# An expert block's gate and up products with the weights standing in TensorE's array, copied there by VectorE

## The chip, the cores and the metric

The kernel runs on one core of a Trainium2 chip. The metric is the device time of one execution in microseconds; lower is better. The time before is the median of three runs.

## What is computed

A layer on 4 x 1024 tokens of width 256, in fp32. After a layer norm, the output is the input plus a windowed attention (16 heads of 16, window 128) plus a mixture of experts. The part that the change touches is the routed experts:

```python
affinity = sigmoid(hidden @ router_w)                  # 64 experts
top_scores, top_idx = top_k(affinity, 8)
top_w = top_scores / (sum(top_scores) + 1e-9)
gate_out = einsum('bsh,ehi->bsei', hidden, expert_gate_k)   # h = 256, i = 128
up_out   = einsum('bsh,ehi->bsei', hidden, expert_up_k)
expert_act = silu(gate_out) * up_out
routed = einsum('bsei,eih->bsh', expert_act * router_mask[..., None], expert_down_k)
```

Only the 8 chosen experts of a token have a share (`router_mask`) that is not zero, so the kernel computes those alone.

## The kernel before

Five stages follow each other, each an own block of programs for the engines: `project` (norm, q, k, v, router), `route` (every token gets a slot in the list of its expert; shared expert), `experts`, `attend`, `merge`. The change lies in `experts` (lines 807 to 1040) alone.

The slots of all experts are padded to blocks of 128, 320 blocks in all (`NB_ROUTED`). One block is one expert's work on 128 tokens. A step handles 16 blocks (`XR`); step 0 and the last step (`LAST`, number 19) are written out, the others are a hardware loop (`every`, L851). The engines run freely and are held together by semaphores. For block r:

- GpSimd (POOL) gathers the 128 token rows of 320 words (256 of x, 64 shares of experts) from DRAM into `xb`, a ring of 16, with one indirect DMA (L898). Before the gather of block r + 16 it waits until `a_sb` of block r is written (`act_ready`, L896), since the share of the expert is read from `xb` there.
- SyncE (SP) issues, block by block in one queue: the store of block r's result rows (L864, after `ys_ready`), then the weights of block r + 8 (L479, after `y_ready`, in `load_weights`), 384 KB per expert, a DMA under a condition that moves data only if the block begins a new expert. The rings are `ys` with 4 places (`YR`) and `wb` with 8 (`WR`). Every 8 blocks it reads 8 table words into registers (L873, `fields`). In the last four steps it also loads attention's first stacks (L871).
- TensorE (PE): `turn_x` transposes the rows, two 128x128 transposes (L918); `gate_up` multiplies with the transposed x standing in the array and the 256 columns of gate and up moving, for both halves of the contraction (L926); `turn_a` transposes the product `a_sb` (L932); `down` multiplies it with the down projection, 256 columns moving (L939). The profile shows two records for each fp32 product, with a weight load each, and one for each transpose. The order in a step's iteration r is `turn_a(r+1)`, `down(r)`, `turn_x(r+4)`, `gate_up(r+3)`.
- ScalarE (ACT) copies the transposed x out of PSUM (L973) and takes silu of the gate half (L981).
- VectorE (DVE) in iteration r: `take_y(r)` copies the result to `ys` (L1021; it waits for the store of block r - 4 to have landed, L1019), `copy_a(r+2)` copies the transposed product (L1014), `product(r+3)` multiplies silu(gate), up and the expert's share, a column of `xb` whose number is in a register (L1005).

An expert's place in `wb` and its number come from a packed table: `fields` loads words into the engine's registers at the start of each step, `unpack` shifts and masks them where they are used. PE reads the place words (`AT_F`), DVE the expert words (`E_F`).

The tiles in PSUM are double: banks `PX`, `GU`, `PA`, `Y`, two of each.

## Time and profile before

| | us |
|---|---|
| median of three runs | 1398.66 (1398.4 to 1406.65) |
| the profiled execution, its own time | 1399.52 |
| its span in the profile | 1397.7 |
| busy: PE / weight loads / DVE / ACT / POOL | 1215.1 / 793.8 / 892.9 / 592.1 / 646.1 |

Times in the rows below are microseconds from the start of the span. "PE" is a matmul or transpose, "PEld" a weight load, "SPq" the issuing of a DMA by SyncE. The number behind L is the line. In brackets stands how long the engine was idle before the row and what ended that; "issue" means that nothing in the profile held it back. Experts runs from about 265 to 875.

### The profile page before, as it was taken

The page shows a single profiled execution, that of the slowest core. Times are in us where ns is not written, and L with a number is a line of the kernel's source. Part 1 is how long each engine was busy: PE and PEld are TensorE (multiplying, and loading weights), DVE is VectorE, ACT ScalarE, POOL GpSimd, SP SyncE. Part 2 cuts the span into 40 slices and gives each one's busy share as a digit, 9 for nine tenths or more (in the row PEclk, how much of TensorE's full clock was granted, in tenths as well). Part 3 has the DMA queues.
Part 4 walks back from the last instruction along what each step waited for, and adds up shares of the span by engine and source line. Part 5 has one row for each costly group of instructions (what it writes and reads, how often), then busy time and mean ns, then how long its engine had stood idle before and what let it go on. Part 6 is the DMA issues. An engine that isn't in the chain of part 4 may idle for free. (4 is left out here: it accounts for less than half of the span.)

```text
span 1397.7 us, 35016 instructions
## 1 busy us (share of the span) xinstructions
PE 1215.1 (87%) x7400; PEld 793.8 (57%) x7401; DVE 892.9 (64%) x2896; ACT 592.1 (42%) x1579; POOL 646.1 (46%) x666
## 2 busy tenths in 40 slices
PE   6777699769999999999999989888888888888879
PEld 3444366557777777777777767334334333434337
DVE  6778588535555555554555545877777777787833
ACT  3443345423333333333333323355555555555553
POOL 1333303255555555554545543555555555555520
PEclk9999899879999999999999999799999999899999
DMA  8667600157777777776667997254544555444413
GB/s 254 186 185 183 176 1 24 38 158 220 206 209 211 216 214 216 208 209 196 206 199 220 237 168 152 79 135 124 137 120 121 129 128 138 118 117 121 117 43 121
DMA packets 150485, 218.00 MB, mean 156 GB/s; under 512 B 22817, under 2 KB 123169, under 8 KB 150434
## 3 DMA queue, kind: packets, MB, share of 16 engines
q1 hardware_dynamic: 121954, 130.59, 32.1%
q0 software_dynamic: 27648, 86.02, 25.2%
q10 hardware_dynamic: 832, 0.79, 0.2%
q8 instruction: 23, 0.38, 0.1%
q14 instruction: 28, 0.23, 0.1%
HBM read 247.46 MB, written 70.26 MB: 227 GB/s over the span
## 5 line engine op out<-in xcount | busy, mean ns | idle before, releaser
L898 POOL DMA_INDIRECT xb<-token_rows,idx_ring_x x320 | 303.4, 948 | 274.2 <-issue 151.8
L926 PE MATMUL psum<-wb,xTe 128*128 x1280 | 341.8, 390 | 29.8 <-DMA wb<-in_w_exp 18.4
L1519 POOL DMA_INDIRECT yg<-expert_rows,idx_ring x256 | 262.4, 1025 | 202.6 <-PE psum L1227 121.5
L1349 ACT ACTIVATE pT<-psum 128x384 f32<-128x384 f32 (+1 forms) x512 | 218.3, 464 | 222.5 <-PE psum L1227 190.7
L1414 DVE CUSTOM_DVE_ANT_0 masked<-psum,mask_q 128x384 f32<-128x384 f32 (+1 forms) x512 | 251.6, 520 | 85.3 <-PE psum L1234 40.8
L926 PEld LDWEIGHTS psum<-wb,xTe 128*128 128x128 f32 x1280 | 223.3, 195 | 54.6 <-issue 35.5
L1234 PE MATMUL psum<-qk 96*128 96x384 bf16 (+1 forms) x512 | 174.2, 343 | 42.2 <-DVE nmax L1414 33.2
L1014 DVE COPY aT<-psum 128x128 f32<-128x128 f32 x320 | 93.2, 291 | 178.9 <-PE psum L932 131.7
L939 PE MATMUL psum<-wb,aT 128*128 x640 | 199.2, 394 | 2.3 <-issue 0.2
L973 ACT COPY xTe<-psum 128x256 f32<-128x256 f32 x320 | 119.3, 373 | 189.5 <-PE psum L918 141.2
L1242 PE MATMUL psum<-qk 98*128 98x384 bf16 (+1 forms) x512 | 170.7, 335 | 13.0 <-ACT pT L1349 11.4
L981 ACT ACTIVATE gate<-psum 128x128 f32<-128x128 f32 x320 | 88.9, 278 | 212.7 <-PE psum L926 174.4
L1021 DVE COPY ys<-psum 128x256 f32<-128x256 f32 x320 | 134.3, 420 | 56.7 <-DMA expert_rows<-ys 33.0
L1005 DVE SCALAR_TENSOR_TENSOR a_sb<-gate,xb,psum 128x128 f32<-128x128 f32 x320 | 111.1, 347 | 58.5 <-issue 35.8
L1227 PE MATMUL psum<-consts_bf 128*128 128x256 bf16 (+1 forms) x512 | 139.8, 273 | 0.0
L918 PE MATMUL psum<-ident,xb 128*128 128x128 f32 x640 | 124.6, 277 | 6.7 <-DMA xb<-token_rows,idx_ring_x 6.7
L1255 PE MATMUL psum<-pT,va 128*32 128x256 f32 (+1 forms) x1792 | 128.3, 359 | 0.2 <-ACT pT L1349 0.2
L939 PEld LDWEIGHTS psum<-wb,aT 128*128 128x128 f32 x640 | 98.2, 194 | 31.9 <-issue 11.4
L918 PEld LDWEIGHTS psum<-ident,xb 128*128 128x128 f32 x640 | 91.7, 144 | 41.0 <-DMA xb<-token_rows,idx_ring_x 7.5
L1234 PEld LDWEIGHTS psum<-qk 96*128 96x128 bf16 x512 | 52.5, 103 | 105.8 <-DVE nmax L1414 62.1
L1242 PEld LDWEIGHTS psum<-qk 98*128 98x128 bf16 x512 | 51.3, 100 | 90.5 <-issue 42.2
L932 PE MATMUL psum<-ident,a_sb 128*128 128x128 f32 x320 | 89.8, 281 | 13.6 <-DVE a_sb L1005 12.9
(140 smaller groups left out, 1298.7 us busy)
## 6 DMA issues: line engine op xcount, KB each, us to landing
wb<-in_w_exp SPq DMA_DIRECT2D x320, 384.0 KB
expert_rows<-ys SPq DMA_DIRECT2D x320, 128.0 KB
qk<-q_stacks SPq DMA_DIRECT2D x32, 384.0 KB
q_stacks<-wb SPq DMA_DIRECT2D x32, 192.0 KB, 2.7
qk<-k_parts SPq DMA_DIRECT2D x32, 192.0 KB
k_parts<-wb SPq DMA_DIRECT2D x28, 192.0 KB, 2.7
token_rows<-rows SPq DMA_DIRECT2D x8, 640.0 KB, 3.3
xb<-token_rows,idx_ring_x POOLq DMA_INDIRECT x320
```

Of the source, the lines that this page charges most:

```text
L898: nc.gpsimd.indirect_dma_start(out=xb[:, r, :], out_offset=None, in_=rows_d, in_offset=bass.IndirectOffsetOnAxis(ap=idx_ring[:, q, r:r + 1 ...
L918: last = nc.tensor.transpose(banks[PX + r % 2][:, h * P:(h + 1) * P], xb[:, r % XR, h * P:(h + 1) * P], ident[:, :])
L926: last = nc.tensor.matmul(banks[GU + r % 2][:, 0:2 * I], xT[:, r % 2, h, :], wb[:, bass.ds(at + h * 2 * I, 2 * I)], start=(h == 0), stop=( ...
L939: nc.tensor.matmul(banks[Y + r % 2][:, 0:D], aT[:, r % 2, :], wb[:, bass.ds(at + 4 * I, D)], start=True, stop=True).then_inc(y_ready, 1)
L1021: nc.vector.tensor_copy(ys[:, r % YR, :], banks[Y + r % 2][:, 0:D]).then_inc(ys_ready, 1)
L1227: return nc.tensor.matmul(out, ident_b, mask, start=False, stop=True, skip_group_check=True)
L1234: nc.tensor.matmul(ring_bank(ahead_entry(like(g), i, hh))[:, 0:(hi - lo) * P], qk[0:KS, q, 0, hh, i * P:(i + 1) * P], qk[0:KS, q, 1, hh, l ...
L1242: nc.tensor.matmul(key_bank(j, hh)[:, 0:(hi - lo) * P], qk[0:KM, q, 1, hh, j * P:(j + 1) * P], qk[0:KM, q, 0, hh, lo * P:hi * P], start=Tr ...
L1255: last = nc.tensor.matmul(banks[OB + bank][32 * hh:32 * hh + 32, (a - HT * bank) * P:(b - HT * bank) * P], va[:, hh, j, :], pT[:, (j % 2) ...
L1349: nc.scalar.activation(pT[:, (j % 2) * HG + hh, 0:(hi - lo) * P], key_bank(j, hh)[:, 0:(hi - lo) * P], ACT.Exp).then_inc(p_ready, 1)
L1414: nc.vector.tensor_tensor_reduce(masked[:, (i * HG + hh) % 2, 0:(hi - lo) * P], ring_bank(place)[:, 0:(hi - lo) * P], mask_q[:, side:side ...
L1519: nc.gpsimd.indirect_dma_start(out=yg[:, h, k, :], out_offset=None, in_=y_d, in_offset=bass.IndirectOffsetOnAxis(ap=idx_ring[:, h, k:k + 1 ...
```

## The change

The transposed x is now the moving operand and the weights stand in the array, so that gate and up come out with the hidden index on the partitions, in the shape in which `down` needs them. The transpose of the product, its two PSUM banks, `a_sb` and VectorE's copy of it go. A product has 128 columns moving in place of 256, and there are four where there were two. The weights' place in `wb` is known only at run time; VectorE copies each block's 512 columns of gate and up to one of two fixed places `wgu`. The share is no longer a factor of the product (in the new layout it would differ along the columns) but of the result rows in `take_y`. GpSimd's wait goes from `act_ready` to `ys_ready`, PE runs x two blocks ahead instead of three, and VectorE reads both tables. Lines without content are left out of the diff.

```diff
--- before.py
+++ after.py
@@ -808,6 +808,8 @@
     rows_d, y_d = keep["rows_d"], keep["y_d"]
     ident, meta, packed, slot_ids, banks, wb = (
         keep[name] for name in ("ident", "meta", "packed", "slot_ids", "banks", "wb"))
@@ -820,6 +822,8 @@
     def sems(name, n):
         return [sem(f"{name}{i}") for i in range(n)]
+    NW = 2
@@ -827,18 +831,19 @@
     xb = sb("xb", [P, XR, ROW])
     idx_ring = sb("idx_ring_x", [P, 2, XR], I32)
     xT = sb("xTe", [P, 2, 2, P])
-    gate = sb("gate", [P, 2, I])
-    a_sb = sb("a_sb", [P, 2, I])
+    gate = sb("gate", [P, 2, P])
     aT = sb("aT", [P, 2, P])
+    wgu = sb("wgu", [P, NW, 2, 2 * I])
     x_in, w_in, y_out = sems("xb_in", XR), keep["w_in"], keep["y_out"]
     idx_ready = sem("idx_ready_x")
-    px_ready, xT_ready, gu_ready, gate_ready, act_ready = (
-        sem("px_ready"), sem("xTe_ready"), sem("gu_ready"), sem("gate_ready"), sem("act_ready"))
-    pa_ready, aT_ready, y_ready, ys_ready = sem("pa_ready"), sem("aT_ready"), sem("y_ready"), sem("ys_ready")
+    px_ready, xT_ready, wgu_ready, g_ready, u_ready, gate_ready, act_ready = (
+        sem("px_ready"), sem("xTe_ready"), sem("wgu_ready"), sem("g_ready"), sem("u_ready"), sem("gate_ready"),
+        sem("act_ready"))
+    y_ready, ys_ready = sem("y_ready"), sem("ys_ready")
     tick = sem("tick")
-    PX, GU, PA, Y = 0, 2, 4, 6
+    PX, G, U, Y = 0, 2, 4, 6
     LAST = NB_ROUTED // XR - 1
     assert NB_ROUTED % XR == 0 and LAST > 1 and LAST % 2 == 1 and MB * P >= NB_ROUTED + WR
@@ -886,14 +891,14 @@
         def _(pool):
             def step(i, q):
                 if not first(i) or q > 1:
-                    pool.wait_ge(act_ready, i * (2 * XR) + (q - 1) * XR)
+                    pool.wait_ge(ys_ready, i * (2 * XR) + (q - 1) * XR)
                     pool.sem_inc(tick, 1)
                 nc.gpsimd.tensor_copy(idx_ring[:, q, :], slot_ids[:, bass.ds(i * (2 * XR) + q * XR, XR)]
                                       ).then_inc(idx_ready, 1)
                 pool.wait_ge(idx_ready, i * 2 + q + 1)
                 for r in range(XR):
                     if not first(i) or q > 0:
-                        pool.wait_ge(act_ready, i * (2 * XR) + (q * XR + r - XR + 1))
+                        pool.wait_ge(ys_ready, i * (2 * XR) + (q * XR + r - XR + 1))
                         pool.sem_inc(tick, 1)
                     nc.gpsimd.indirect_dma_start(
                         out=xb[:, r, :], out_offset=None, in_=rows_d,
@@ -919,48 +924,40 @@
                                                xb[:, r % XR, h * P:(h + 1) * P], ident[:, :])
                 last.then_inc(px_ready, 1)
-            def gate_up(i, r, at):
-                pe.wait_ge(w_in[r % WR], i * (16 * XR // WR) + 16 * (r // WR + 1))
+            def gate_up(i, r):
+                pe.wait_ge(wgu_ready, i * XR + r + 1)
                 pe.wait_ge(xT_ready, i * XR + r + 1)
-                for h in range(2):
-                    last = nc.tensor.matmul(banks[GU + r % 2][:, 0:2 * I], xT[:, r % 2, h, :],
-                                            wb[:, bass.ds(at + h * 2 * I, 2 * I)], start=(h == 0), stop=(h == 1))
-                last.then_inc(gu_ready, 1)
-            def turn_a(i, r):
-                pe.wait_ge(act_ready, i * XR + r + 1)
-                nc.tensor.transpose(banks[PA + r % 2][:, 0:P], a_sb[:, r % 2, :], ident[:, :]).then_inc(pa_ready, 1)
+                if not first(i) or r > 1:
+                    pe.wait_ge(act_ready, i * XR + (r - 1))
+                for part, bank, ready in ((0, G, g_ready), (1, U, u_ready)):
+                    for h in range(2):
+                        last = nc.tensor.matmul(banks[bank + r % 2][:, 0:P],
+                                                wgu[:, r % NW, h, part * I:(part + 1) * I], xT[:, r % 2, h, :],
+                                                start=(h == 0), stop=(h == 1))
+                    last.then_inc(ready, 1)
             def down(i, r, at):
                 if not first(i) or r > 1:
                     pe.wait_ge(ys_ready, i * XR + (r - 1))
-                pe.wait_ge(aT_ready, i * XR + r + 1)
+                pe.wait_ge(act_ready, i * XR + r + 1)
                 nc.tensor.matmul(banks[Y + r % 2][:, 0:D], aT[:, r % 2, :], wb[:, bass.ds(at + 4 * I, D)],
                                  start=True, stop=True).then_inc(y_ready, 1)
             def step(i):
-                words = fields(pe, packed[:, AT_F, :], XR // PACK + 1, i * (XR // PACK), WORD)
-                at = [unpack(words, k, WR - 1) * WCOLS for k in range(XR + 3)]
+                words = fields(pe, packed[:, AT_F, :], XR // PACK, i * (XR // PACK), WORD)
+                at = [unpack(words, k, WR - 1) * WCOLS for k in range(XR)]
                 for r in range(XR):
-                    if exists(i, r + 1):
-                        turn_a(i, r + 1)
                     down(i, r, at[r])
-                    if exists(i, r + 4):
-                        turn_x(i, r + 4)
                     if exists(i, r + 3):
-                        gate_up(i, r + 3, at[r + 3])
-            words = fields(pe, packed[:, AT_F, :], 1, 0, WORD)
-            at = [unpack(words, k, WR - 1) * WCOLS for k in range(3)]
-            turn_x(0, 0)
-            turn_x(0, 1)
-            gate_up(0, 0, at[0])
-            turn_x(0, 2)
-            gate_up(0, 1, at[1])
-            turn_a(0, 0)
-            turn_x(0, 3)
-            gate_up(0, 2, at[2])
+                        turn_x(i, r + 3)
+                    if exists(i, r + 2):
+                        gate_up(i, r + 2)
+            for r in range(3):
+                turn_x(0, r)
+                if r > 0:
+                    gate_up(0, r - 1)
             every(pe, step)
         @block.scalar
@@ -968,7 +965,7 @@
             def copy_x(i, r):
                 if not first(i) or r > 1:
-                    act.wait_ge(gu_ready, i * XR + (r - 1))
+                    act.wait_ge(u_ready, i * XR + (r - 1))
                 act.wait_ge(px_ready, i * XR + r + 1)
                 nc.scalar.copy(xT[:, r % 2, :, :].rearrange("p h q -> p (h q)"), banks[PX + r % 2][:, 0:D]
                                ).then_inc(xT_ready, 1)
@@ -977,8 +974,8 @@
                 if not first(i) or r > 1:
                     act.wait_ge(act_ready, i * XR + (r - 1))
-                act.wait_ge(gu_ready, i * XR + r + 1)
-                nc.scalar.activation(gate[:, r % 2, :], banks[GU + r % 2][:, 0:I], ACT.Silu).then_inc(gate_ready, 1)
+                act.wait_ge(g_ready, i * XR + r + 1)
+                nc.scalar.activation(gate[:, r % 2, :], banks[G + r % 2][:, 0:P], ACT.Silu).then_inc(gate_ready, 1)
             def step(i):
                 for r in range(XR):
@@ -996,47 +993,52 @@
         @block.vector
         def _(dve):
-            def product(i, r, e):
+            def copy_w(i, r, at):
+                dve.wait_ge(w_in[r % WR], i * (16 * XR // WR) + 16 * (r // WR + 1))
+                if not first(i) or r >= NW:
+                    dve.wait_ge(u_ready, i * XR + (r - NW + 1))
+                nc.vector.tensor_copy(wgu[:, r % NW, :, :].rearrange("p h c -> p (h c)"), wb[:, bass.ds(at, 4 * I)]
+                               ).then_inc(wgu_ready, 1)
+            def product(i, r):
                 dve.wait_ge(gate_ready, i * XR + r + 1)
-                if not first(i) or r > 1:
-                    dve.wait_ge(pa_ready, i * XR + (r - 1))
-                nc.vector.scalar_tensor_tensor(a_sb[:, r % 2, :], gate[:, r % 2, :],
-                                               xb[:, r % XR, bass.ds(e + W_COL, 1)], banks[GU + r % 2][:, I:2 * I],
-                                               ALU.mult, ALU.mult).then_inc(act_ready, 1)
-            def copy_a(i, r):
+                dve.wait_ge(u_ready, i * XR + r + 1)
                 if not first(i) or r > 1:
                     dve.wait_ge(y_ready, i * XR + (r - 1))
-                dve.wait_ge(pa_ready, i * XR + r + 1)
-                nc.vector.tensor_copy(aT[:, r % 2, :], banks[PA + r % 2][:, 0:P]).then_inc(aT_ready, 1)
-            def take_y(i, r):
+                nc.vector.tensor_tensor(aT[:, r % 2, :], gate[:, r % 2, :], banks[U + r % 2][:, 0:P], ALU.mult
+                                        ).then_inc(act_ready, 1)
+            def take_y(i, r, e):
                 if not first(i) or r >= YR:
                     dve.wait_ge(y_out[r % YR], i * (16 * XR // YR) + 16 * (r // YR))
                 dve.wait_ge(y_ready, i * XR + r + 1)
-                nc.vector.tensor_copy(ys[:, r % YR, :], banks[Y + r % 2][:, 0:D]).then_inc(ys_ready, 1)
+                nc.vector.tensor_scalar(ys[:, r % YR, :], banks[Y + r % 2][:, 0:D],
+                                        xb[:, r % XR, bass.ds(e + W_COL, 1)], None, ALU.mult).then_inc(ys_ready, 1)
             def step(i):
-                words = fields(dve, packed[:, E_F, :], XR // PACK + 1, i * (XR // PACK), WORD)
-                e = [unpack(words, k, NE - 1) for k in range(XR + 3)]
+                words = fields(dve, packed[:, E_F, :], XR // PACK, i * (XR // PACK), WORD)
+                e = [unpack(words, k, NE - 1) for k in range(XR)]
+                places = fields(dve, packed[:, AT_F, :], XR // PACK + 1, i * (XR // PACK), WORD)
+                at = [unpack(places, k, WR - 1) * WCOLS for k in range(XR + 3)]
                 for r in range(XR):
-                    take_y(i, r)
-                    if exists(i, r + 2):
-                        copy_a(i, r + 2)
+                    if exists(i, r + 1):
+                        product(i, r + 1)
+                    take_y(i, r, e[r])
                     if exists(i, r + 3):
-                        product(i, r + 3, e[r + 3])
-            words = fields(dve, packed[:, E_F, :], 1, 0, WORD)
-            e = [unpack(words, k, NE - 1) for k in range(3)]
-            product(0, 0, e[0])
-            product(0, 1, e[1])
-            copy_a(0, 0)
-            product(0, 2, e[2])
-            copy_a(0, 1)
+                        copy_w(i, r + 3, at[r + 3])
+            places = fields(dve, packed[:, AT_F, :], 1, 0, WORD)
+            at = [unpack(places, k, WR - 1) * WCOLS for k in range(3)]
+            copy_w(0, 0, at[0])
+            copy_w(0, 1, at[1])
+            copy_w(0, 2, at[2])
+            product(0, 0)
             every(dve, step)
```

## Rows read from the trace of the kernel before

**Rows 1.** Busy time by stretch: experts' middle and its end; columns as named

```profile
core 0: us, PE busy (x) PEld busy (x) DVE busy (x) ACT busy (x) POOL busy (x), PEclk, DMA share, GB/s
...
334.00:757.00 423.00, 398.08 (x2083) 323.23 (x2082) 227.84 (x694) 150.06 (x463) 222.81 (x247) 0.98 0.71 209
757.00:875.00 118.00, 110.37 (x572) 88.30 (x570) 62.88 (x195) 40.40 (x126) 52.79 (x51) 0.99 0.88 187
```

**Rows 2.** Timeline of a block without a stall: start, length, instruction

```profile
446.71 0.94 POOL L898 DMA_INDIRECT xb<-token_rows,idx_ring_x  x1 [0.68 <-issue]
...
447.97 0.27 PE L932 MATMUL psum<-ident,a_sb 128*128 128x128 f32 x1
...
448.02 0.02 SPq L479 DMA_DIRECT2D wb<-in_w_exp  x1
448.08 0.60 PE L939 MATMUL psum<-wb,aT 128*128 x2
448.18 0.35 SPq L864 DMA_DIRECT2D expert_rows<-ys  x1
...
448.33 0.94 POOL L898 DMA_INDIRECT xb<-token_rows,idx_ring_x  x1 [0.68 <-issue]
...
448.51 0.38 PE L918 MATMUL psum<-ident,xb 128*128 128x128 f32 x2
...
448.73 1.03 PE L926 MATMUL psum<-wb,xTe 128*128 x4
...
449.60 0.27 PE L932 MATMUL psum<-ident,a_sb 128*128 128x128 f32 x1
...
449.63 0.02 SPq L479 DMA_DIRECT2D wb<-in_w_exp  x1
...
449.80 0.35 SPq L864 DMA_DIRECT2D expert_rows<-ys  x1
```

**Rows 3.** Groups and waits, 334 to 757: result copies with idle time, PE's and SP's waits

```profile
L1021 DVE COPY ys<-psum 128x256 f32<-128x256 f32 x231 | 96.9, 419 | 33.5 <-DMA expert_rows<-ys 18.6 <-issue 13.4 <-PE psum L939 1.0
...
PE psum L926 <- DMA wb<-in_w_exp: 18.1, 14, 2.0
...
SPq L864 <- DVE ys L1021: 2.1, 3, 1.2
```

**Rows 4.** Timeline of SP's queue with no gather under way

```profile
652.32 0.35 SPq L864 DMA_DIRECT2D expert_rows<-ys  x1
...
653.58 0.35 SPq L864 DMA_DIRECT2D expert_rows<-ys  x1
...
654.85 0.35 SPq L864 DMA_DIRECT2D expert_rows<-ys  x1
```

**Rows 5.** Line 479 on SP: count, shortest/median/longest ns, first and last start

```profile
L479 SPq FUSED_REGOPS  x960: 3/61/717, 209.5 to 864.7; - x192
```

**Rows 6.** Groups by form on VectorE, whole span: busy us, mean ns

```profile
L1021 DVE COPY ys<-psum 128x256 f32<-128x256 f32 x320 | 134.3, 420 | 56.7 <-DMA expert_rows<-ys 33.0 <-issue 17.8 <-PE psum L939 4.9
L1005 DVE SCALAR_TENSOR_TENSOR a_sb<-gate,xb,psum 128x128 f32<-128x128 f32 x320 | 111.1, 347 | 58.5 <-issue 35.8 <-ACT gate L981 12.8
L1014 DVE COPY aT<-psum 128x128 f32<-128x128 f32 x320 | 93.2, 291 | 178.9 <-PE psum L932 131.7 <-issue 26.8 <-remote 17.3
...
L404 DVE CAST consts_bf<-consts_f 128x640 bf16<-128x640 f32 x1 | 0.5, 487 | 0.0
...
L403 DVE COPY ident<-consts_f 128x128 f32<-128x128 f32 x1 | 0.2, 221 | 0.0
```

**Rows 7.** Timeline of VectorE at the start of a step

```profile
672.15 0.42 DVE L1021 COPY ys<-psum 128x256 f32<-128x256 f32 x1 [0.98 <-issue]
```

**Rows 8.** Timeline: VectorE and GpSimd beside each other, in `project` and in `attend`

```profile
38.71 2.82 DVE L330 TENSOR_SCALAR xn<-xin,small 128x256 f32<-128x256 f32 x4
...
901.62 0.69 DVE L1452 TENSOR_TENSOR yg<-yg 128x512 f32<-128x512 f32 x1
...
901.88 1.25 POOL L1519 DMA_INDIRECT yg<-expert_rows,idx_ring  x1 [0.30 <-issue]
```

## The prediction, made before the changed kernel was run

> **What bounds the kernel now.** I read the table of busy time by stretch first. In experts' middle, 334 to 757, PE is busy 398 of 423 us at a clock of 0.98 [rows 1]; the reader sees an engine that looks like the bound, for 231 blocks [rows 3], so 423 / 231 = 1.83 us each. The timeline of one block says that PE needs less: from L932 at 447.97 to the next at 449.60 are 1.63 us, made of 0.11 (the transpose of the product, to L939), 0.43 (down, to L918), 0.22 (two transposes, to L926) and 0.87 (gate and up) [rows 2]. 1.83 - 1.63 = 0.20 us per block is something else; over 231 blocks 46 us.
>
> The waits name it. PE waits 18.1 us for weights, and DVE waits 18.6 us for stores of result rows to land [rows 3]. Both are issued by one queue, SP's, which itself waits for DVE's results in 3 blocks only, 2.1 us of 423 [rows 3]. A queue that all but never waits for its input is full. The same timeline shows its cycle: stores at 448.18 and 449.80, 1.62 us apart, just PE's pace [rows 2]. Where no gather runs, the cycle is 1.26 and 1.27 us [rows 4]. The difference is the gather: POOL's gathers start at 446.71 and 448.33, and SP's issue for the weights comes at 448.02 and 449.63, 1.31 and 1.30 later each time, while the register instructions of that line, 61 ns in the median, take up to 717 ns [rows 2, 5]. So SP seems to be held for some 0.35 us net in each gather, and every eighth block its table read comes on top. I read experts' middle as held by SP, with PE close behind (1.63 against 1.83).
>
> In the end, 757 to 875, DMA engines are busy 0.88 of the time [rows 1]; there the landing of the stores sets the pace, four blocks per round.
>
> **The change, part by part.** All sums are against the profiled execution's 1399.5 us (span 1397.7 and 1.8 around it), which is 0.9 above the median.
>
> PE. The product's transpose goes: 0.11 us. Gate and up: before, four records with 256 columns moving in 0.87 us, 0.216 each; now eight with 128. The two transposes of L918, 128 columns each with another weight load, take 0.38 us of which one is 0.277 (its own length), so they follow at 0.11 us: eight cost 0.86 to 0.88, nothing gained or lost. If a weight load did not hide behind so short a product, each would cost up to twice that, 0.86 more per block; the transposes, the nearest row, speak against it, and I take the lower end. A gain beyond the halving is excluded, since a load for each stands in the way. Down is unchanged, and waits for one engine less. Per block 1.63 - 0.11 = 1.52 us, over 320 blocks 35 us: the most that the change can bring. The records per block go from 9 to 12.
>
> DVE. Removed: the copy of the product, 0.29 [rows 6]. The product loses its scalar operand, 0.35 to about 0.29. `take_y` gains one: 0.42 + (0.35 - 0.29) = 0.48. Added: a copy of 512 columns between two places of SBUF. Copies and casts there took 221 ns for 128 columns and 487 for 640 [rows 6], 0.52 ns a column, so 0.42 us; by the rate of copies out of PSUM (420 - 291 for 128 more columns, 1.0 ns) it would be 0.68. I take 0.42, the nearest form. Sum: from 1.06 to 1.19 (bound 1.45) us per block, under PE's 1.52, so it is hidden in the steady run.
>
> DVE at a step's start reads two tables instead of one. Today the first result copy there stands after 0.98 us of "issue" [rows 7]; the second read adds 0.6 to 0.8 us, in 19 steps 11 to 15 us if PE has to wait for it, 0 if SP is behind by more than that. I take 0 to 5.
>
> Waits that move. The weights' wait goes from PE to DVE: behind it on DVE stand the next product and result copy. It comes an iteration earlier in the program, but PE uses the copy an iteration later; the slack stays within half a microsecond. The result copy now stands in front of the weight copy that `gate_up` needs about one block later, where before a late result copy reached PE only at the second `down` after it. What a late store may cost DVE before PE sees it falls from 2 x 1.63 - 0.43 - (0.42 + 0.29) = 2.1 us to 0.22 + 0.87 + 0.43 + 0.22 - (0.48 + 0.42) = 0.84. Of 18.6 us of such waits [rows 3] PE saw hardly any; now it sees most, but SP, not PE, has the work. POOL's gather is released some three iterations later (`ys_ready`), and its x is used one later: of 15 iterations between them 13 are left, 20 us, and a gather with its pause takes 1.62 at this pace. I cost that at nothing. ACT's work is unchanged.
>
> SP. Nothing of its program changes. Its cycle is what was read above. What PE saves shows only where SP has to wait for PE: in the first 40 or so blocks, and in the gathers' coming earlier within SP's cycle. First blocks: 24 x 0.11 = 3 us. Middle: of the 0.36 us by which a gather lengthens SP's cycle (1.62 against 1.26) I give a tenth back, 0.03 us x 231 = 7. End: stores set the pace, 0. Sum: 10 us less, give or take the step starts.
>
> A rule of the Trainium skill speaks against the change. First the rows: in `project`, four VectorE instructions from SBUF to SBUF of 256 columns took 2.82 us together, 0.70 each, where the copy and cast of rows 6 would give 0.29; GpSimd works beside them. And in `attend` a gather was 1.25 us long, not 0.95, when it began within a VectorE instruction with two inputs in SBUF: it lasted 0.30 longer, about the rest of that instruction (902.31 - 901.88 = 0.43) [rows 8]. So the two engines do hold each other up. No row shows a plain copy of VectorE beside a gather, and that is what the change adds, once per block.
> "SBUF — State Buffer", section "SBUF: two separate sides", of the Trainium skill says that a VectorE copy in a two-port mode, fp32 from SBUF to SBUF among them, keeps GpSimd from writing the descriptors of its DMAs. By it the sum would be that of rival (b), 1427, without it 1389; no row of this trace decides.
>
> **The rivals.**
> (a) PE decides after all. For it: 398 of 423 us busy, and that the stalls of SP could be an effect of DMAs in flight, not of its program. Against it: SP's 2.1 us of waiting. It would give 35 us less the step starts' 11: 24 less, 1375. With the step starts hidden, 1365.
> (b) Slower: VectorE's copy lengthens the gathers. Place: GpSimd's descriptor work beside `copy_w`. A copy of 0.42 and a gather of 0.95 meet, in a period of 1.83, with chance (0.42 + 0.95) / 1.83 = 0.75, and then cost half a copy, 0.21: 0.16 us per block, and since SP is held through the gather, SP's cycle grows by that. 231 x 0.16 = 37 us, less the 10 above: 1427. It decides as soon as SP's cycle is the bound, which it is today. Against it: POOL can repeat a gather after 0.95 + 0.30 = 1.25 us [rows 8], so it has 0.5 us per block to lose.
> (c) SP keeps exactly its pace, and the smaller reserve for late stores and DVE's second table read cost some: 1399 to 1408. It is the forecast's upper neighbour and counts as no change.
>
> **How the numbers follow.** Forecast, SP-bound with a small gain: 1399.5 - 10 = 1389.5, as a median 1389; its own range is 1380 to 1398. Chance 0.42. Rival (a) 0.24, (c) 0.17, (b) 0.17. A measurement of this kernel tells about 1% from no change, 1384.7 to 1412.6. Of the forecast's chance about a fifth lies below 1384.7, with (a) that is 0.33 for faster; (b) and the far ends of the unknown costs (a weight load that shows, a copy at 0.68) give 0.19 for slower; 0.48 is left for no change. Range: from (a)'s 1366 to (b)'s 1424.
>
> **What would show it.** In the profile after: 12 PE records per block, 128-column products at 0.11 us; L932's and L1014's groups gone; `wgu` copies of 0.42 us; stores on SP still 1.55 to 1.65 us apart within a step, with next to no wait of SP; PE with new idle time in front of the gate and up products, for VectorE's weight copy; 1.75 to 1.83 us per block. Wrong, if SP begins to wait for results in most blocks and the blocks come at 1.6 us (then (a)), or if L898 grows above 0.95 us on average (then (b)), or the `wgu` copies above 0.45.

## The result, and the profile after

The changed kernel takes 1462.15 us in the median (1459.34 to 1466.94, ten runs), against 1403.46 us (1398.4 to 1411.29, ten runs) for the kernel before on the same chip: a ratio of 1.042, 95% interval 1.039 to 1.045. The forecast was 1389, its range 1366 to 1424. It is slower by 59 us, outside the range and beyond rival (b).

The table of busy time by stretch (columns as in [rows 1]), then the groups, then the waits in the same stretch as [rows 3]:

```profile
334.00:757.00 423.00, 353.78 (x2526) 313.25 (x2525) 234.65 (x632) 129.63 (x422) 203.77 (x224) 0.99 0.65 189
```

```profile
L1021 DVE TENSOR_SCALAR ys<-psum,xb 128x256 f32<-128x256 f32 x211 | 102.1, 484 | 83.4 <-PE psum L944 32.6 <-DMA expert_rows<-ys 27.3 <-issue 15.8
...
L1012 DVE TENSOR_TENSOR aT<-gate,psum 128x128 f32<-128x128 f32 x210 | 59.3, 283 | 105.3 <-remote 45.8 <-ACT gate L978 32.1 <-PE psum L944 13.4
```

```profile
POOL xb L903 <- DVE ys L1021: 144.7, 73, 3.1
...
PE psum L944 <- DVE aT L1012: 49.3, 38, 2.8
DVE aT L1012 <- remote: 45.8, 23, 3.6
```

The granted clock is no lower (0.99), the DMA engines do less (0.65 against 0.71), and PE is busy 354 us where it was busy 398 [rows 1]. In these 423 us 211 blocks pass where 231 did [rows 3]: 423 / 211 = 2.00 us each against 1.83, and 0.174 x 320 = 56 us is nearly the whole loss. PE now waits 49.3 us for VectorE's product, where before it waited for weights, and the product in turn waits 45.8 us for "remote", something that the profile can't name, up to 3.6 us at a time. SP waits for its inputs once in the stretch, 0.5 us.

The groups of the page of the changed kernel, line, count, busy us and mean ns:

```profile
L903 POOL DMA_INDIRECT xb<-token_rows,idx_ring_x x320 | 305.8, 956 | 323.0 <-DVE ys L1021 209.4
L934 PE MATMUL psum<-xTe,wgu 128*128 128x128 f32 x2560 | 351.1, 281 | 27.2 <-DVE wgu L1002 18.8
...
L1002 DVE COPY wgu<-wb 128x512 f32 x320 | 156.5, 489 | 7.9 <-issue 6.6
```

The parts cost about what was worked out: eight products a block, result copies of 484 ns, gathers of 0.956 us. The weight copy takes 489 ns, not 420. The timeline of two blocks without a stall answers to [rows 2]:

```profile
501.58 0.60 PE L944 MATMUL psum<-wb,aT 128*128 x2
...
503.13 0.60 PE L944 MATMUL psum<-wb,aT 128*128 x2
...
503.56 0.38 PE L923 MATMUL psum<-ident,xb 128*128 128x128 f32 x2
...
503.78 1.06 PE L934 MATMUL psum<-xTe,wgu 128*128 128x128 f32 x8
...
503.98 0.37 ACT L970 COPY xTe<-psum 128x256 f32<-128x256 f32 x1 [0.76 <-PE psum L923]
...
504.67 0.60 PE L944 MATMUL psum<-wb,aT 128*128 x2
```

From `down` to `down` are 1.55 and 1.54 us, against 1.63: in these bursts the change does what it should. ScalarE takes the turned rows at 503.98, 0.04 after their end (503.56 + 0.38). A few us earlier, the same chain in a stall:

```profile
489.72 1.12 POOL L903 DMA_INDIRECT xb<-token_rows,idx_ring_x  x1 [0.30 <-issue]
...
490.29 0.38 PE L923 MATMUL psum<-ident,xb 128*128 128x128 f32 x2
...
490.47 0.02 SPq L479 DMA_DIRECT2D wb<-in_w_exp  x1
...
491.14 0.94 POOL L903 DMA_INDIRECT xb<-token_rows,idx_ring_x  x1 [0.30 <-issue]
...
491.91 0.01 SPq L869 DMA_DIRECT2D expert_rows<-ys  x1
...
492.39 0.94 POOL L903 DMA_INDIRECT xb<-token_rows,idx_ring_x  x1 [0.30 <-issue]
...
493.42 0.37 ACT L970 COPY xTe<-psum 128x256 f32<-128x256 f32 x1 [3.47 <-PE psum L923]
493.63 0.95 POOL L903 DMA_INDIRECT xb<-token_rows,idx_ring_x  x1 [0.30 <-issue]
...
494.11 0.01 SPq L479 DMA_DIRECT2D wb<-in_w_exp  x1
495.55 0.34 SPq L869 DMA_DIRECT2D expert_rows<-ys  x1
495.69 0.28 ACT L978 ACTIVATE gate<-psum 128x128 f32<-128x128 f32 x1 [1.91 <-PE psum L934]
...
496.00 0.29 DVE L1012 TENSOR_TENSOR aT<-gate,psum 128x128 f32<-128x128 f32 x1 [2.86 <-ACT gate L978]
...
496.74 1.03 PE L944 MATMUL psum<-wb,aT 128*128 x2 [1.73 <-DVE aT L1012]
...
497.64 0.94 POOL L903 DMA_INDIRECT xb<-token_rows,idx_ring_x  x1 [3.06 <-DVE ys L1021]
```

Four gathers start 1.42, 1.25 and 1.24 us apart. While they do, everyone else goes on late: ScalarE starts on rows turned at 490.67 only at 493.42, 2.75 us after; two stores of SP stand 3.64 us apart (491.91 to 495.55), where 1.26 do when no gather runs [rows 4]; VectorE's product follows ScalarE's late gate. Then nothing is released for the next gather until 497.64. Short gaps between gathers and long ones, by turns, are the rhythm of the changed kernel.

### The profile page after: what moved, and what is told of

Same layout as the page of the kernel before. It is cut to its first block and busy times, and to the rows that moved or that the text cites. A ratio compares the mean times of both kernels' runs of the same rounds, so it can differ in the third digit from the quotient of the medians.

```text
span 1460.8 us, 37367 instructions
## 1 busy us (share of the span) xinstructions
PE 1209.4 (83%) x8360; PEld 827.6 (57%) x8361; DVE 941.3 (64%) x2896; ACT 582.5 (40%) x1579; POOL 646.0 (44%) x666
## 5 line engine op out<-in xcount | busy, mean ns | idle before, releaser
L934 PE MATMUL psum<-xTe,wgu 128*128 128x128 f32 x2560 | 351.1, 281 | 27.2 <-DVE wgu L1002 18.8
L934 PEld LDWEIGHTS psum<-xTe,wgu 128*128 128x128 f32 x2560 | 318.6, 196 | 37.3 <-DVE wgu L1002 25.5
L944 PE MATMUL psum<-wb,aT 128*128 x640 | 204.2, 401 | 87.7 <-DVE aT L1012 80.2
L1021 DVE TENSOR_SCALAR ys<-psum,xb 128x256 f32<-128x256 f32 x320 | 154.8, 484 | 124.9 <-PE psum L944 59.9
L1012 DVE TENSOR_TENSOR aT<-gate,psum 128x128 f32<-128x128 f32 x320 | 90.4, 283 | 168.9 <-remote 59.3
L1002 DVE COPY wgu<-wb 128x512 f32 x320 | 156.5, 489 | 7.9 <-issue 6.6
L1454 DVE TENSOR_TENSOR yg<-yg 128x512 f32<-128x512 f32 (+1 forms) x128 | 79.5, 622 | 0.1
```

The source lines that it names most:

```text
L934: last = nc.tensor.matmul(banks[bank + r % 2][:, 0:P], wgu[:, r % NW, h, part * I:(part + 1) * I], xT[:, r % 2, h, :], start=(h == 0), sto ...
L944: nc.tensor.matmul(banks[Y + r % 2][:, 0:D], aT[:, r % 2, :], wb[:, bass.ds(at + 4 * I, D)], start=True, stop=True).then_inc(y_ready, 1)
L1002: nc.vector.tensor_copy(wgu[:, r % NW, :, :].rearrange("p h c -> p (h c)"), wb[:, bass.ds(at, 4 * I)]).then_inc(wgu_ready, 1)
L1021: nc.vector.tensor_scalar(ys[:, r % YR, :], banks[Y + r % 2][:, 0:D], xb[:, r % XR, bass.ds(e + W_COL, 1)], None, ALU.mult).then_inc(ys_re ...
```

## The experiments

The kernels with "before" in their name edit the kernel before, the others the changed one. Ratios are to the kernel before on the same chip. It stood at 1400 to 1404 us on all chips but one, and at 1422 and 1424 us on that one, which ran e1, e2, e3, e6, e7, e14, e15 and e16, so times are compared only within a chip. The changed kernel was not run on that chip; where a ratio from it is set beside 1.042, or e16 beside e17, a difference of 1% or so is not shown to come from the edit. The expectations number the theories and say in their words what each is. Theory 2 is the prediction's rival (b), VectorE's copy holding GpSimd up. Theory 4 is that of the stall above: a gather holds SP's instructions, and, as it was widened later, the signals between the engines, and does it twice when it follows the last one closely. Counted from the starts of the gathers in 340 to 740, with the runs of one edit beside each other:

| kernel | ratio (95%) | gathers | gaps under 1.6 us | gaps over 2.5 us |
|---|---|---|---|---|
| before | 1 | 218 | 69 | 21 |
| changed | 1.042 (1.039 to 1.045) | 199 | 106 | 53 |
| e1, before, copy added | 1.005 (1.002 to 1.008) | 216 | 53 | 19 |
| e2, before, later release | 1.015 (1.010 to 1.020) | 206 | 79 | 41 |
| e3, changed, still later release | 1.030 (1.026 to 1.034) | 198 | 92 | 59 |
| e6, changed, copy on ScalarE | 1.037 (1.031 to 1.043) | 195 | 91 | 57 |
| e4, before, stores on ScalarE's queue | 0.983 (0.978 to 0.988) | 231 | 73 | 7 |
| e5, changed, the same | 1.042 (1.036 to 1.047) | 197 | 95 | 60 |
| e10, before, pause 320 | 0.991 (0.988 to 0.994) | 224 | 90 | 13 |
| e9, changed, pause 320 | 0.993 (0.988 to 0.997) | 226 | 44 | 16 |
| e12, before, stores and pause 320 | 0.984 (0.980 to 0.988) | 233 | 94 | 4 |
| e11, changed, stores and pause 320 | 0.991 (0.987 to 0.995) | 231 | 40 | 11 |
| e18, changed, stores and pause 400 | 0.995 (0.992 to 0.998) | 226 | 91 | 24 |
| e13, changed, stores and pause 480 | 1.002 (1.000 to 1.005) | 220 | 0 | 24 |
| e15, before, stores and pause 4 x 16 | 0.990 (0.984 to 0.996) | 218 | 84 | 18 |
| e14, changed, stores and pause 4 x 16 | 1.052 (1.046 to 1.057) | 187 | 101 | 64 |
| e16, changed, copy on ScalarE, pause 320 | 1.037 (1.031 to 1.044) | 195 | 115 | 53 |
| e17, changed, copy on ScalarE, pause 480 | 0.987 (0.981 to 0.994) | 229 | 0 | 15 |
| e7, before, no gathers | 0.953 (0.948 to 0.957) | | | |
| e8, changed, no gathers | 0.961 (0.957 to 0.966) | | | |

**The parts alone.** e1: the kernel before, VectorE also copies each block's 512 columns, to a tile that nobody reads, and reads the second table.

```diff
+            def copy_w(i, r, at):
+                dve.wait_ge(w_in[r % WR], i * (16 * XR // WR) + 16 * (r // WR + 1))
+                nc.vector.tensor_copy(wgu[:, r % 2, :], wb[:, bass.ds(at, 4 * I)])
...
+                        copy_w(i, r + 3, at[r + 3])
                         product(i, r + 3, e[r + 3])
```

> The kernel before, with VectorE copying the 512 gate and up columns of each block to a tile that nobody reads, and reading the second table at each step's start. Theory 1 (the moved release of the gathers makes SP's cycle longer): SP's cycle stays at 1.83 us, the time within 1% of before, 1403. Theory 2 (VectorE's copy from SBUF to SBUF holds up GpSimd's descriptor work, and with it SP): SP's cycle goes to about 2.0, the time to 1440 or more. Theory 3 (the shorter lead of the new order of VectorE and PE): 1403.

1.005, the copy and the table read together 8 us. The gather's group on its page and the copy's:

```profile
L899 POOL DMA_INDIRECT xb<-token_rows,idx_ring_x x320 | 309.7, 968 | 277.1 <-issue 165.9
...
L1002 DVE COPY wgu<-wb 128x512 f32 x317 | 142.4, 449 | 1.1 <-issue 0.8
```

A gather grew by 0.02 us, not by 0.16: theory 2 falls as the cause of 59 us.

e2 and e3 move the release of the gathers alone, in the kernel before to where the change has it, and in the changed one from the result copy of a block to the product of the block two further on, which VectorE makes some 0.6 us later.

```diff
-                        pool.wait_ge(act_ready, i * (2 * XR) + (q * XR + r - XR + 1))
+                        pool.wait_ge(ys_ready, i * (2 * XR) + (q * XR + r - XR + 1))
```

```diff
-                        pool.wait_ge(ys_ready, i * (2 * XR) + (q * XR + r - XR + 1))
+                        pool.wait_ge(act_ready, i * (2 * XR) + (q * XR + r - XR + 3))
```

> The kernel before, with GpSimd's two waits on act_ready turned to ys_ready, nothing else. Theory 1: SP's cycle grows to about 2.0 us, time 1440 to 1460. Theories 2 and 3: 1403 within 1%.

> The changed kernel, with the gather of block r + 16 released by the product of block r + 2 (which VectorE makes behind the result copy of block r) in place of that result copy: the release comes about 0.6 us later. Theory 1: the gather falls on another part of SP's cycle, the time moves by 20 us or more, towards 1400. Theories 2 and 3: 1462 within 1%.

e2 1.015, 22 us for one wait whose data nobody lacks: PE does not wait for x, but the gaps over 2.5 us double, 21 to 41. That is about half of what theory 1 expected (to 1440 from 1403, 37 us, at the least). e3 comes to 1.030 with a release that is later still, so lateness by itself does not account for the cost; whether its 1.2% under 1.042 is the edit's or the chip's can't be told. The place of the release matters, and is not the whole.

e6: the weight copy and its table read go to ScalarE.

```diff
-                nc.vector.tensor_copy(wgu[:, r % NW, :, :].rearrange("p h c -> p (h c)"), wb[:, bass.ds(at, 4 * I)]
+                nc.scalar.copy(wgu[:, r % NW, :, :].rearrange("p h c -> p (h c)"), wb[:, bass.ds(at, 4 * I)]
```

> The changed kernel, with the weights' copy and the second table on ScalarE, which has 1.1 us per block to spare; VectorE has no copy from SBUF to SBUF left. Theory 2: SP's cycle goes back to 1.83 or less, the time to 1400 or below. Theories 1 and 3: 1450 to 1465.

1.037, on the slower chip: with VectorE freed of the copy nearly all of the loss stays, as do the long gaps (57). It is not VectorE's load.

**SP's load.** e4 and e5: the stores of result rows are issued from ScalarE's queue, a block later.

```diff
-                    store(i, r)
...
+            def store(i, r):
+
+                act.wait_ge(ys_ready, i * XR + r + 1)
+                act.dma_start(y_d[bass.ds(i * (XR * P) + r * P, P), :], ys[:, r % YR, :]).then_inc(y_out[r % YR], 16)
...
+                    if not first(i) or r > 0:
+                        store(i, r - 1)
```

> The kernel before, with the stores of the result rows issued from ScalarE's queue, one block later in its program, in place of SP's. SP as the bound: SP has 0.4 to 0.6 us less per block, it begins to wait, and the blocks come at PE's pace of 1.63 to 1.72 us: 30 to 50 us less, ratio 0.965 to 0.98. If SP is not the bound: ratio 0.995 to 1.01.

> The changed kernel, with the stores on ScalarE's queue in the same way. SP as the bound: the loss goes, and what PE saves shows: 1.55 to 1.65 us per block, ratio to before 0.94 to 0.97, below the run before it. Theory 3 (the shorter lead costs time by itself, whoever stores): ratio 1.00 or more.

SP's waits, in 340 to 740, first of e4, then of e5:

```profile
SPq L479 <- PE psum L933: 34.7, 43, 2.3
```

```profile
SPq L479 <- PE psum L938: 55.4, 65, 1.2
SPq L479 <- remote: 44.6, 40, 3.0
```

In the kernel before, SP was the bound: relieved of the stores it begins to wait, and the time falls by 1.7%, a little less than the 2 to 3.5% expected. In the changed kernel the same edit gives SP 100 us of waiting and the kernel nothing. So the changed kernel is not held by SP's work, and the theory with SP's queue alone falls. What the late starts hit there is the chain between the engines; on the waits of e5:

```profile
PE psum L938 <- DVE aT L1014: 61.3, 53, 2.5
DVE aT L1014 <- ACT gate L977: 54.5, 27, 2.2
```

**The gathers' spacing.** e9 and e10: behind each gather GpSimd clears 320 bf16 columns of a tile that nobody reads, so that the next gather starts 1.5 us later at the earliest instead of 1.25.

```diff
+    pause = sb("pause", [P, XR, 320], BF16)
...
                     ).then_inc(x_in[r], 16)
+                    nc.gpsimd.memset(pause[:, r, :], 0.0).then_inc(paused, 1)
```

> The changed kernel, with a write of 320 bf16 columns by GpSimd to a tile that nobody reads after each gather (16 places, waited for once per 16), so that gathers cannot follow each other faster than every 1.6 us or so, where before they could after 1.25. Nothing else. Theory 4 (the faster blocks bring gathers closer together than 1.6 us, and a gather that close behind another holds SP's queue twice, 0.7 us each, where one further away holds it once): the second holds go from 79 of 193 gathers to under 20, SP's cycle from 2.01 to about 1.85 us, the ratio to before from 1.042 to 1.01 or less. Theory 3 (the shorter lead of VectorE and PE): the ratio stays at 1.04. If GpSimd itself becomes the bound, SP begins to wait and the ratio goes above 1.04.

> The same write after each gather in the kernel before. Theory 4: its 28 second holds of 211 go too, worth 28 x 0.5 us at most: ratio 0.99 to 1.00. Theory 3: 1.00.

More work for GpSimd, and the loss is gone: 1.042 to 0.993. Only 44 of 225 gaps are now under 1.6 us, and the long gaps fall from 53 to 16. The kernel before gains 0.9%.

e12 and e11 have both cures.

> The kernel before with both cures: stores of result rows issued from ScalarE's queue, and a GpSimd memset of 320 bf16 columns behind each gather, so that no two start within 1.5 us. Theory 4 expects the two to add in part: SP has slack already by the stores that left it (ratio 0.983 alone), and the spacing took 0.009 alone; expected 0.975 to 0.983, cycle 1.68 to 1.72. If the spacing helps only through SP's queue, nothing is left for it to give: 0.983.

> The changed kernel with both cures. With the stores moved alone it stayed at 1.042, with PE waiting for VectorE's product and that for ScalarE's gate, though SP then waited 100 us. Theory 4, widened: the second hold also delays the signals between the engines, so the spacing must cure this kernel as well: ratio 0.98 to 0.99, gaps over 2.5 us between gathers from 58 to under 20. A rival by which ScalarE's queue with the stores in it is what makes the changed kernel slow expects it to stay above 1.02.

0.984 and 0.991: in the kernel before the pause adds nothing to the stores' move; in the changed one the stores' move, worth nothing alone, adds little to the pause. The rival that ScalarE's queue made e5 slow falls.

e13 and e18 widen the memset (the tile then has 8 places, and GpSimd waits for its own memsets once per 8 gathers in place of 16).

```diff
-    pause = sb("pause", [P, XR, 320], BF16)
+    pause = sb("pause", [P, 8, 480], BF16)
```

> As the one with both cures, but the memset has 480 columns instead of 320 (about 0.24 us longer), so that gathers are at least 1.7 us apart. Theory 4 expects the second hold to vanish (it was seen at 38% of the gathers with 1.6 to 1.7 us and at none above), at the price that GpSimd itself now sets a cycle of 1.72 to 1.76: about the same time as with 320 columns or a little less, ratio 0.975 to 0.99. If the spacing acts in another way than through the second hold, longer is plainly worse: over 1.0.

> The changed kernel with the stores on ScalarE's queue and a memset of 400 columns: between 320 (0.991) and 480 (1.002). If the price of the pause and the second hold trade evenly: 0.990 to 0.997; a best width between the two would show as under 0.988.

1.002 and 0.995: wider is no better than 320. e13's expectation (0.975 to 0.99) missed. In e13 no gap is under 1.6 us any more; GpSimd is busy 341 of 400 us (339 in e11), and PE waits for x, which it never does in e11:

```profile
PE psum L928 <- DMA xb<-token_rows,idx_ring_x: 25.9, 36, 2.2
```

In e18 91 gaps are under 1.6 us, but none under 1.56, and it stands at 0.995. So the column "under 1.6 us" is a coarse measure: e16 below has 91 gaps of 1.50 us, and 1.037.

e14 and e15: four memsets of 16 columns in place of the wide one.

```diff
-                    nc.gpsimd.memset(pause[:, r, :], 0.0).then_inc(paused, 1)
+                    for k in range(4):
+                        nc.gpsimd.memset(pause[:, r, k * 16:(k + 1) * 16], 0.0).then_inc(paused, 1)
```

> The changed kernel, stores on ScalarE's queue, and behind each gather four memsets of 16 bf16 columns instead of one of 320. If it is the spacing that cures, and the wide memset has a price of its own by the SBUF port it shares with VectorE's copy, this one has the copy back near 0.48 us and is a little faster than with the wide memset: ratio 0.975 to 0.985. If the remaining loss is the one hold per gather, it stays at 0.991. If the four memsets together take under 0.3 us, the gathers stay close and the ratio lies between 0.99 and 1.04.

> The same two edits in the kernel before. With the wide memset and the stores on ScalarE's queue it stood at 0.984, as with the stores alone: the pause gave nothing more there. Expected the same again, 0.980 to 0.986.

0.990 for e15, a little above its 0.980 to 0.986. The four memsets were meant as the cheaper pause and are too short: in e14 the shortest gap is 1.37 us, and 101 of 186 are under 1.6. The changed kernel is at 1.052, outside even the case expected for that. So an instruction behind the gather cures nothing; it has to move the next one far enough.

e16 and e17 are the sharpest pair. Both have the copy on ScalarE and the stores on SP. They differ in the memset's width and, as e13, in the tile's places and GpSimd's wait for them; and they ran on two chips, e16 on the slower one.

> The changed kernel with the copy of the weights and its table read on ScalarE, stores on SP, and the wide memset behind each gather. The copy on ScalarE alone was at 1.037. If the spacing cures whatever engine copies, and the memset no longer meets VectorE's copy: ratio 0.985 to 0.992, a little under the 0.993 of the same with the copy on VectorE. If the memset's contention cost nothing, 0.993 or somewhat above, since ScalarE's copy lengthens the chain from TensorE's turned rows to the gate.

> As the last kernel with the copy on ScalarE, memset of 480 columns instead of 320 (its two-place table taken in two halves of eight). Theory 4: the spacing decides, the floor of the gaps goes from 1.50 to about 1.69 us, the second hold vanishes: from 1.037 to between 0.99 and 1.01, with gaps over 2.5 us from 53 to under 25. Rival: the copy on ScalarE makes the chain too long, whatever the gathers do: it stays at 1.03 or above, since a longer pause can only cost.

GpSimd's timeline of e16, then of e17:

```profile
502.92 0.95 POOL L908 DMA_INDIRECT xb<-token_rows,idx_ring_x  x1 [0.21 <-issue]
503.88 0.38 POOL L912 MEMSET pause<- 128x320 bf16 x1
504.46 0.95 POOL L908 DMA_INDIRECT xb<-token_rows,idx_ring_x  x1 [0.21 <-issue]
...
507.56 0.95 POOL L908 DMA_INDIRECT xb<-token_rows,idx_ring_x  x1 [1.77 <-DVE ys L1037]
```

```profile
501.66 0.95 POOL L911 DMA_INDIRECT xb<-token_rows,idx_ring_x  x1 [0.16 <-issue]
502.62 0.51 POOL L915 MEMSET pause<- 128x480 bf16 x1
503.29 0.95 POOL L911 DMA_INDIRECT xb<-token_rows,idx_ring_x  x1 [0.16 <-issue]
504.24 0.52 POOL L915 MEMSET pause<- 128x480 bf16 x1
505.73 0.95 POOL L911 DMA_INDIRECT xb<-token_rows,idx_ring_x  x1 [0.97 <-DVE ys L1040]
```

With 320 columns the memset takes 0.38 us and the gathers follow at 1.50 (91 of 194) to 1.54: 1.037, as without it. e16's expectation missed. With 480 they follow at 1.63: 0.987. The 0.09 to 0.13 us more, spent by an engine on work that nobody needs, take 5% off the time, against 1.7% between the two chips. The rival (the chain through ScalarE is too long) is out. It also explains e9, by the memset's groups of e9 and e16, in 340 to 740:

```profile
L912 POOL MEMSET pause<- 128x320 bf16 x227 | 111.6, 492 | 0.1
```

```profile
L912 POOL MEMSET pause<- 128x320 bf16 x196 | 74.6, 380 | 0.1
```

In e9 the memset met VectorE's copy, took 492 ns instead of 380, and so set most gathers (124 of 225) 0.959 + 0.492 + 0.21 = 1.66 us apart by accident.

**Without gathers.** e7 and e8 leave out the 304 gathers behind the first 16 (later blocks compute on stale rows), and PE's wait for them.

```diff
-                pe.wait_ge(x_in[r % XR], i * 16 + 16 * (r // XR + 1))
+                if first(i) and r < XR:
+                    pe.wait_ge(x_in[r % XR], i * 16 + 16 * (r // XR + 1))
...
+                    if first(i) and q == 0:
+                        nc.gpsimd.indirect_dma_start(
```

> The kernel before, in which only the rows of the first 16 blocks are gathered; the 304 later gathers are left out. SP's own cycle without a gather is 1.26 us, TensorE's 1.63 plus some 0.07 for the table reads as in the changed kernel without gathers (1.616 against 1.54): TensorE decides. Expected 1.70 us per block, (1.83 - 1.70) x 304 = 40 us less than before, 1361 us, ratio 0.97; that is 20 to 30 us more than the changed kernel without gathers (ratio 0.961), which would be what the change gives TensorE when nothing else interferes. If SP still set the cycle, no more than 10 us would be gained.

> The changed kernel, in which GpSimd gathers the rows of the first 16 blocks only; the 304 later gathers are left out (the output then differs, since later blocks compute on stale rows). Theory 4 (each gather holds SP's instructions, and in part the signals between the engines, for up to 0.7 us; a gather within 1.6 us of the last one does it twice) expects that all long register operations of SP vanish and that PE's own 1.54 us per block decides: about (2.006 - 1.54) x 304 = 142 us less than the changed kernel, 1320 us, ratio to before 0.94. A rival by which the changed kernel is slow through its own chain (copy of the weights, silu, product, with a lead of 0.84 us) whatever the gathers do expects a cycle that stays at 1.8 or more, ratio 0.99 or above.

The ratios are to kernels before on two chips (1424 and 1400 us). The kernels' own medians were 1358.65 and 1341.23 us; how far the chips' difference of 24 us enters here, where no gather runs, can't be told, nor how much of e7's miss it is (0.953 where 0.97 was expected). The profiles can be compared by the block; the stretch 340 to 740 of e7, then of e8, and the result copies of e8:

```profile
340.00:740.00 400.00, 397.73 (x2163) 330.03 (x2162) 233.86 (x721) 156.37 (x481) 2.97 (x15) 1.00 0.42 132
```

```profile
340.00:740.00 400.00, 389.57 (x2963) 359.06 (x2963) 269.71 (x741) 160.29 (x494) 3.17 (x16) 1.00 0.44 137
```

```profile
L1023 DVE TENSOR_SCALAR ys<-psum,xb 128x256 f32<-128x256 f32 x247 | 119.6, 484 | 97.8 <-PE psum L946 96.1
```

e7 makes 9 records a block, 2163 / 9 = 240 blocks, 1.66 us each, PE busy 398 of 400 us: TensorE is the bound at last. e8 makes 12, 247 blocks, 1.62 us each. The change alone is worth 0.04 to 0.05 us a block, about 15 us in 320, less than the 20 to 30 of e7's expectation; e8's own (ratio 0.94, measured 0.961) had left out the step starts. The late starts are gone from e8: the product waits for ScalarE's gate 3 times, 5.1 us, where e5 had 27 and 54.5. What is left out here is the issuing of the gathers and their traffic as well (the DMA engines' share is 0.42 and 0.44, where it was 0.71 and 0.65), so these two runs do not tell one from the other.

## Why the prediction was wrong

**What bounds the kernel now**: right. SP's queue held the kernel before, and e4 shows it, 1.7% for taking the stores off it. That the gather is what slows SP was right too, but "SP seems to be held for some 0.35 us net in each gather" takes for a constant what depends on the gap to the last gather. I counted on SP, in 340 to 740, the stretches of over 0.3 us from the start of one instruction to the start of the next (behind the issue of a DMA, from its end). 196 of 217 gathers in the kernel before and 176 of 198 in the changed one have one that ends about 1.3 us after their start. A second one, of over 0.6 us, that ends within 1.0 us of the start depends on the gap to the gather before:

| gap, us | kernel before | changed kernel |
|---|---|---|
| under 1.3 | 17 of 19 | 22 of 22 |
| 1.3 to 1.5 | 5 of 10 | 47 of 48 |
| 1.5 to 1.7 | 6 of 102 | 22 of 52 |
| over 1.7 | 1 of 86 | 0 of 76 |

The limit is a choice. Counted from 0.3 us on, every gather below 1.5 us has one in both kernels, and above 1.7 us 21 of 86 and 16 of 76 have. The changed kernel has 70 of its 198 gathers below 1.5 us, the kernel before 29 of 217. The same count over 0.6 us, for the kernels that leave the stores on SP (without them SP waits by itself), goes roughly with the time, which is a parallel and no proof: 2 in e17 (0.987), 16 in e9 and in e10 (0.993, 0.991), 29 in the kernel before, 30 in e1 (1.005), 64 in e2 (1.015), 90 in e3 (1.030), 85 in e6 and in e16 (1.037 both), 91 in the changed kernel (1.042).

**PE** (1.63 - 0.11 = 1.52): nearly right. 1.54 is measured in the bursts, with no extra price for the eight weight loads. Without gathers, e7 against e8 gives 0.05 a block with the step starts in, half of the 0.11.

**DVE**: right in kind. 484 ns for the result copy (0.48), 283 for the product (0.29); the weight copy 489 for 0.42, 418 ns without gathers (103.2 / 247 in e8), so it is stretched beside them. e1 puts copy and table read together at 8 us.

**Waits that move**: this is the step that failed. "POOL's gather is released some three iterations later ... I cost that at nothing." I asked only whether x would come too late. It never did; what mattered was how closely the gathers follow each other. That move alone cost 1.5% in the kernel before (e2). The changed kernel, in which only the gathers' spacing was then widened, went from 1.042 to 0.993 (e9). The other half, as I read it, is the chain. The prediction saw the lead fall from 2.1 us to 0.84, but weighed it against late stores only. Starts late by up to 2.75 us beside close gathers exceed it; results then come in a bunch, release gathers in a bunch, and these cause the next. So the price is not in any one engine's busy time.

**SP** ("I give a tenth back, 0.03 us x 231 = 7"): wrong in sign. The faster bursts put gathers closer, and the cycle went from 1.83 to 2.00 us. The 3 us for the first blocks were counted for 24 blocks, where the sentence before speaks of 40; that is 1 or 2 us.

**The rivals.** (a) fell: PE is busy 354 of 423 us, less than before. (b) was the right sign by the wrong mechanism: it had VectorE's copy lengthen the gathers, which stayed at 0.956 us (0.948 before). The page "SBUF — State Buffer" of the Trainium skill, section "SBUF: two separate sides", was one ground for it; the effect that it describes is small here (0.968 against 0.948 us a gather in e1) and e1 prices it, with the table read, at 0.5%. (c) was too mild.

**The list of signs**: 12 records, products at 0.11 us apart and missing L932 and L1014 came true. PE's new idle time before gate and up for the weight copy came too, but is 11.4 us in 334 to 757, where 49.3 stand before `down`. "1.75 to 1.83 us per block" did not come (2.00). Copies "above 0.45" and gathers above 0.95 us were named as signs of (b): both came, the gathers by 0.006 us, and misled. SP still never waited, which I had as a sign of the forecast; it fits any cause that holds SP.

What is shown: in the changed kernel the spacing of the gathers decides between 1.04 and 0.99 (e9 against the changed kernel, e17 against e16, the latter on two chips), with the engine that copies, SP's program and the gathers' count left as they were. What is argued from the timelines alone: that late signals, and not late instructions, are what ScalarE and VectorE suffer; the profile shows only the late start. That the short gaps feed the long ones is read from the rhythm, not tried. Open is also why the kernel before bears the same share of short gaps better (94 under 1.6 us in e12, and 0.984; 39 of 205 under 1.3 us in e2, and 1.015, where the changed kernel has 22 of 198). Its longer lead is my reading; no run restored that lead in the changed kernel.

**The best version** is e4, the kernel before with its stores on ScalarE's queue, 0.983 (e12 is equal to it). With its cures the changed kernel comes to 0.987 (e17) and 0.991 (e11), no better than e4: the transpose that it saves is worth about 15 us, 1% of the time, by e7 and e8, and the pause that it needs seems to cost about as much. e17 has its stores on SP, and VectorE waits 115.4 us for them to land in 340 to 740; the wider pause with the copy on ScalarE and the stores moved was not run.

## What to carry to other kernels

When an engine looks held by another's instruction, read how the hold depends on the spacing of those instructions before giving it a fixed price, and ask of every moved wait what rhythm it gives to the engine behind it, not only whether its data come in time. An engine with slack that works in bursts can cost more than one that is busy; a plain test is to add useless work behind its instruction, in two widths. Before shortening the bound's neighbour, relieve the bound: here the stores on a second queue gave 1.7% at once.

## What the runs showed of the hardware

- Gathers by indirect DMA on GpSimd, 0.95 us each, hold back other engines' progress. With none, PE is busy 397.7 of 400 us (e7); with gathers 1.24 to 1.42 us apart, ScalarE started up to 2.75 us after its input was complete. Between 1.50 to 1.54 us of spacing (e16) and 1.63 us (e17) the ratio of the changed kernel with its copy on ScalarE falls from 1.037 to 0.987.
- A GpSimd memset and a VectorE copy from SBUF to SBUF stretch each other. The memset of 320 bf16 columns took 380 ns beside ScalarE's copy and 492 to 500 beside VectorE's; VectorE's copy of 512 fp32 columns took 418 ns without gathers (e8), 432 and 474 beside gathers (e1, changed kernel), 640 and 656 beside gathers and memsets (e9, e11). The last on the group of e11:

```profile
L1012 DVE COPY wgu<-wb 128x512 f32 x228 | 149.6, 656 | 0.0
```

- The same kernel before ran in 1400 to 1404 us on all chips but one, and in 1422 and 1424 us on that one, up to 1.7% apart. What differs was not looked into.
